# A masked graph layer stack on Trainium2: adjacency pieces stored as closed blocks, block rows 1 to 7 loaded whole

**Trace summary.** One profiled execution on the slowest core, in us unless ns is written; L12 is line 12 of the kernel. 1 busy time (PEld: TensorE's weight loads), 2 busy tenths in 40 slices (PEclk: granted clock), 3 DMA queues, 4 the chain that ended last, 5 costly groups with the idle time before them and its releaser, 6 DMA issues.

```text
span 203.8 us, 3047 instructions; the slowest of 8 cores (194.1 to 203.8 us)
## 1 busy us (share of the span) xinstructions
PE 160.0 (78%) x848; PEld 72.3 (35%) x848; DVE 101.3 (50%) x385; ACT 54.8 (27%) x137; POOL 46.2 (23%) x47
## 2 busy tenths in 40 slices
PE   0362227575498859999999999999999999999930
PEld 0330002212354334553553334343334344446620
DVE  2926381971776159863627203445403544505773
ACT  0573213243267635983111001111001011011000
POOL 2035310340524335235033000303000303000422
PEclk9999999579799979999999999999999999999996
DMA  4999999999899998299996000000000000000020
GB/s 97 163 284 219 232 252 233 177 245 209 250 153 216 312 339 274 67 281 301 371 344 253 2 0 0 0 3 0 0 0 0 0 3 2 0 0 3 0 77 26
DMA packets 12064, 27.46 MB, mean 135 GB/s; under 512 B 1808, under 2 KB 5136, under 8 KB 12048
## 3 DMA queue, kind: packets, MB, share of 16 engines
q1 hardware_dynamic: 12048, 27.27, 50.2%
HBM read 26.74 MB, written 0.52 MB: 134 GB/s over the span
## 4 chain that ended last, share of the span: by engine, by line
PE 60%; SPq 25%; DMA 9%; DVE 2%; issue 2%; POOLq 1%; ACT 0%; DVEq 0%; ACTq 0%
PE acc L384 38%; SPq L276 14%; SPq L274 10%; DMA k_upper<-adj_t 9%; PE acc L345 7%; PE turned L330 4%; PE gates L384 3%; PE turned L366 3%; PE acc L348 3%; PE gates L319 1%; PE turned L364 1%; POOLq L108 1%; DVE gates L622 0%; DVE k_upper L675 0%; DVE k_upper L579 0%
## 5 line engine op out<-in xcount | busy, mean ns | idle before, releaser
L384 PE MATMUL acc<-adjacency,k_upper 128*64 128x512 f32 (+1 forms) x384 | 77.2, 558 | 0.0
L384 PEld LDWEIGHTS acc<-adjacency,k_upper 128*64 128x64 f32 x384 | 27.8, 137 | 45.0 <-issue 42.7
L319 PE MATMUL gates<-u_right,u_left 128*128 128x512 bf16 (+3 forms) x40 | 16.9, 428 | 27.2 <-DVE k_upper L579 26.8
L569 DVE TENSOR_TENSOR k_upper<-k_upper,adjacency 128x512 f32<-128x512 f32 (+3 forms) x29 | 18.9, 650 | 26.8 <-DMA k_upper<-adj_t 26.8
L454 ACT ACTIVATE gates<-gates 128x512 f32<-128x512 f32 (+3 forms) x40 | 20.9, 524 | 32.3 <-PE gates L319 32.1
L547 POOL TENSOR_TENSOR rstd<-variance,minus_half 128x8 f32<-128x8 f32 (+1 forms) x7 | 12.1, 1730 | 75.4 <-DVE variance L615 71.2
L579 DVE SCALAR_TENSOR_TENSOR k_upper<-k_upper,gates 128x512 f32<-128x512 f32 (+3 forms) x40 | 23.6, 601 | 3.7 <-POOL k_upper L521 3.0
L675 DVE SCALAR_TENSOR_TENSOR k_upper<-turned,k_upper 128x64 f32<-128x64 f32 x48 | 7.5, 221 | 35.6 <-PE turned L366 35.5
L348 PE MATMUL acc<-k_upper,degree_h 128*64 128x512 f32 (+3 forms) x80 | 24.8, 620 | 0.0
L521 POOL TENSOR_TENSOR k_upper<-k_upper,adjacency 128x512 f32<-128x512 f32 x11 | 16.9, 1544 | 32.8 <-DMA k_upper<-adj_t 32.8
L461 ACT ACTIVATE adjacency<-turned 128x512 f32<-128x512 f32 (+3 forms) x36 | 18.7, 524 | 8.3 <-PE turned L330 7.8
(11 more groups left out here) (65 smaller groups left out, 121.6 us busy)
## 6 DMA issues: line engine op xcount, KB each, us to landing
adjacency<-adj SPq DMA_DIRECT2D x18, 512.0 KB, 12.1
k_upper<-adj_t SPq DMA_DIRECT2D x10, 512.0 KB, 20.3
adjacency<-adj SPq DMA_DIRECT2D x4, 448.0 KB, 12.1
adjacency<-adj SPq DMA_DIRECT2D x4, 384.0 KB, 13.1
adjacency<-adj SPq DMA_DIRECT2D x4, 320.0 KB, 12.7
adjacency<-adj SPq DMA_DIRECT2D x4, 256.0 KB, 11.3
k_upper<-adj_t SPq DMA_DIRECT2D x2, 448.0 KB, 17.2
k_upper<-adj_t SPq DMA_DIRECT2D x2, 384.0 KB, 18.3
```

The source lines that it names most:

```text
L319: nc.tensor.matmul(gates[:, u % GATES, 0:unit_cols(m, c)], ul[:, m * P:(m + 1) * P], ur[:, n0:n0 + unit_cols(m, c)], start=True, stop=True ...
L384: m = nc.tensor.matmul(acc_of(n)[a * C:(a + 1) * C, :], h[l][:, j * C:(j + 1) * C], Wt[:, j, c * CH + k0 * P:c * CH + k1 * P], start=(j == ...
L569: nc.vector.tensor_tensor(Kt[:, at:at + n], Kt[:, at:at + n], Wt[:, m, lo:lo + n], ALU.add).then_inc(summed, 1)
```

**Timings so far.**

| | us |
|---|---|
| time, three runs | 205.81, 207.08, 207.21 |
| time, median | 207.08 |
| span of the profiled execution, slowest core (6) | 203.8 |
| span of the profiled execution, fastest core (0) | 194.1 |
| PE busy | 160.0 (78% of the span) |
| DVE busy | 101.3 (50%) |
| DMA issued by the kernel | 27.27 MB in 12,048 packets |

**Reference program.**

```python
# x: (8, 2048, 64), adj: (8, 2048, 2048), all float32
h = relu(layernorm(x))
Ws = 0.5 * (adj + swapaxes(adj, -1, -2))
K = Ws * sigmoid(U @ U.T)                  # U: (2048, 16)
d = rsqrt(maximum(K.sum(-1), 1e-12))
x = x + w_scale * einsum('bnm,bmc->bnc', K * d[:, :, None] * d[:, None, :], h)
h = X = relu(layernorm(x))
for l in range(3):                         # adj is used again, transposed
    y = einsum('bji,bjd->bid', adj, h @ W[l]) + b[l] + h
    h = relu(layernorm(y) * gamma[l] + beta[l])
x = x + h
```

**Change tried.** The host stores the pieces of the adjacency one after another in two flat arrays, `upper` (each piece of `adj` followed by the same piece of `adj_t`) and `lower`, in the order in which they are loaded. Each transfer so reads one closed stretch of HBM instead of 128 stretches at a pitch of 8,192 bytes. `SPLIT_ROWS` goes from 8 to 1: only block row 0 is still loaded in two column pieces, and rows 1 to 7 come whole, one semaphore a row. The bytes are the same, and so are their places in SBUF and the instructions of the engines but for the semaphores that they wait on. The small constants are loaded as before.

```diff
--- before.py
+++ after.py
@@ -14,18 +14,33 @@
 CORES = 8
 DEG_EPS = 1e-12
 LN_EPS = 1e-5
-
-
-def adjacency_mixer(nc, x, adj, adj_t, U, w_scale, W, bias, gamma, beta, out):
+U_RANK = 16
+SPLIT_ROWS = 1
+
+
+def upper_pieces(N):
+
+    T = N // P
+    return [(m, lo, hi) for m in range(T) for lo, hi in
+            (((m * P, N // 2), (N // 2, N)) if m < SPLIT_ROWS else ((m * P, N),))]
+
+
+def lower_pieces(N):
+
+    T = N // P
+    return [(m, p * N // 2, min(m * P, (p + 1) * N // 2)) for p in range(2) for m in range(1 + p * T // 2, T)]
+
+
+def adjacency_mixer(nc, x, upper, lower, U, w_scale, W, bias, gamma, beta, out):
     fp32, bf16 = mybir.dt.float32, mybir.dt.bfloat16
     ALU = mybir.AluOpType
     ACT = mybir.ActivationFunctionType
     AX = mybir.AxisListType
 
-    N = adj.shape[0]
-    T = N // P
+    T = U.shape[1] // U_RANK
+    N = T * P
     C = x.shape[1] // T
-    R = U.shape[1] // T
+    R = U_RANK
     L = W.shape[1] // C
     CH = 512
     NC = N // CH
@@ -50,7 +65,6 @@
     NU = len(UNITS)
     FIRST = [UNITS.index((m, m // TC)) for m in range(T)]
     LAST = [UNITS.index((m, NC - 1)) for m in range(T)]
-    SPLIT_ROWS = HT
 
     def first_tile(m, c):
         return max(m, TC * c)
@@ -266,14 +280,20 @@
 
         @block.sync
         def _(sp):
+            def rows_of(src, at, w):
+                return src[at:at + P * w].rearrange("(p w) -> p w", w=w)
+
+            UPPER = upper_pieces(N)
+            LOWER = lower_pieces(N)
+
             def load_row(m, q):
 
-                lo, hi = m * P, N
-                if m < SPLIT_ROWS:
-                    lo, hi = (lo, N // 2) if q == 0 else (N // 2, N)
-                sp.dma_start(Wt[:, m, lo:hi], adj[m * P:(m + 1) * P, lo:hi]).then_inc(w_in[m][q], 16)
+                i = [j for j, piece in enumerate(UPPER) if piece[0] == m][q]
+                lo, hi = UPPER[i][1:]
+                w, src = hi - lo, sum(2 * P * (b - a) for _, a, b in UPPER[:i])
+                sp.dma_start(Wt[:, m, lo:hi], rows_of(upper, src, w)).then_inc(w_in[m][q], 16)
                 at = row_at(m) - m * P
-                sp.dma_start(Kt[:, at + lo:at + hi], adj_t[m * P:(m + 1) * P, lo:hi]).then_inc(w_in[m][q], 16)
+                sp.dma_start(Kt[:, at + lo:at + hi], rows_of(upper, src + P * w, w)).then_inc(w_in[m][q], 16)
 
             sp.dma_start(u_in, U.rearrange("p (t r) -> p t r", t=T)).then_inc(u_loaded, 16)
             sp.dma_start(xr[:, :], x).then_inc(x_in, 16)
@@ -295,7 +315,8 @@
                     sp.wait_ge(contracted[p], m + 1)
                 else:
                     sp.wait_ge(acc_done, p + 1)
-                sp.dma_start(Wt[:, m, lo:hi], adj[m * P:(m + 1) * P, lo:hi]).then_inc(lower_in[m][p], 16)
+                src = sum(P * (b - a) for _, a, b in LOWER[:LOWER.index((m, lo, hi))])
+                sp.dma_start(Wt[:, m, lo:hi], rows_of(lower, src, hi - lo)).then_inc(lower_in[m][p], 16)
 
             for p in range(2):
                 for m in range(1 + p * HT, T):
@@ -824,7 +845,13 @@
         "W": np.ascontiguousarray(np.asarray(L1_gnn_W).transpose(1, 0, 2).reshape(C, L * C)),
         "bias": np.asarray(L1_gnn_b), "gamma": np.asarray(L1_gnn_gamma), "beta": np.asarray(L1_gnn_beta),
     }
-    cores = [{"x": by_partition(x[b]), "adj": np.ascontiguousarray(adj[b]), "adj_t": np.ascontiguousarray(adj[b].T), **shared}
+    def piece_by_piece(arrays, pieces):
+
+        return np.concatenate([a[m * P:(m + 1) * P, lo:hi].reshape(-1) for m, lo, hi in pieces for a in arrays])
+
+    N = adj.shape[1]
+    cores = [{"x": by_partition(x[b]), "upper": piece_by_piece((adj[b], adj[b].T), upper_pieces(N)),
+              "lower": piece_by_piece((adj[b],), lower_pieces(N)), **shared}
              for b in range(CORES)]
     nc = build_program({n: a.shape for n, a in cores[0].items()}, cores[0]["x"].shape)
     r = run_bass_kernel_spmd(nc, cores, core_ids=list(range(CORES)))
```

**Forecast.** The prediction took the slowest core to be bound by loads up to about 80 us, then by TensorE. Two thirds of a 10 us load saving gave 207.1 - 6.5 = 200.6 us, 8 times in 10 between 191 and 208.5.

**Outcome.** Faster: a run takes 9.0% less time than it did.

| | us |
|---|---|
| time before, median of 4 runs (205.81 to 207.47) | 207.15 |
| time after, median of 4 runs (187.58 to 188.93) | 187.86 |
| ratio, 95% interval | 0.9104 (0.9061 to 0.9147) |
| span after, slowest core (7) / fastest core (0) | 187.4 / 183.8 |

The kernel is 19.3 us faster.

The account below looks back on a forecast made before the run.

Parts of the forecast that it names:

- the load of the upper triangle bounds the kernel up to about 80 us: Up to about 80 us the slowest core waits on loads at 201 to 317 GB/s; afterwards TensorE is busy nearly always.
- busy DMA engines at a low rate mean slow packets: In the load stage, engines 94 to 100% busy at 201 to 317 GB/s show slow packets, not a lack of requests.
- at 275 GB/s the 17.9 MB take 65 us, 10 us less: Upper load on the slowest core: rate rises from a mean of 238 to an estimated 275 GB/s, saving 10 us.
- two thirds of the load's saving reach the end, 6.5 us: End of the kernel: TensorE must do the same work in less time, so 6.5 of the 10 us are gained.
- way to slower: Load stage: all 8 cores set the rate; coarser arrival starves TensorE and lowers its clock; 211 us; slower by over 1%: 0.14.
- longer packets and fewer issues in rows 1 to 7 help the rate: Rows 1 to 7: packets up to 7.7 KB instead of at most 4 KB, and fewer issues, help raise the rate.
- the coarser arrival costs little: Rows 1 to 7 loaded whole: about 4 us delay for a row's first units, made up while loads are the limit.
- the load of the lower triangle hides either way: Lower triangle's load: hidden behind TensorE's work before and after the change; no size given.

**Why the prediction was wrong.**

The main cause of the gain of 19.3 us (207.15 to 187.86 us) is the row pitch of 8,192 bytes, which closed blocks take away from the loads of the upper triangle. With the closed blocks and rows 1 to 7 still in halves the kernel took 185.9 us, and 205.4 us before the change on that chip. With 64 unused columns behind each row, a pitch of 8,448 bytes and no block closed, it took 189.9 us against the same 205.4, and at 12,288 bytes 185.6 us against 204.9.

- Step: the load of the upper triangle bounds the kernel up to about 80 us; busy DMA engines at a low rate mean slow packets. Right. With the engines as busy as before the rate of the slowest core from 35 to 50 us went from 210 to 331 GB/s, the packets of core 6 in the first 50 us went from 286 to 204 ns for every 4,096 bytes, and TensorE was busy nearly all the time from about 50 us on instead of 80.
- Step: at 275 GB/s the 17.9 MB take 65 us, 10 us less. This is the first step that failed: the size of the rate. From the third to the 13th slice the page after has 299 to 347 GB/s, 324 in the mean, and at that rate 17.9 MB take 55 us, 20 us less than the 75. The forecast gave no row for its 275. It is the mean of the fastest core from 5 to 65 us before (256, 268, 270 and 306 GB/s in four stretches), but that core suffered from the pitch as well: from 5 to 20 us it went from 256 to 304 GB/s. The kernel before held the better guide: the two best slices of the lower triangle's load have 371 and 344 GB/s. The Trainium skill, HBM Reference, Specifications (TRN2), puts a core's share at about 358 GB/s when both cores of a pair stream; by that rule the ceiling stood above 275. The trace after, with 324 in the mean, agrees with it, though single slices of 5 us go above, as the 371 before the change shows.
- Step: two thirds of the load's saving reach the end, 6.5 us, as the core that gets its loads soonest ends only 9.7 us before the slowest. The second step that failed. Core by core the upper load became 9.8 to 20.2 us shorter and the span 10.0 to 19.8 us shorter; in the mean 14.5 of 15.3 us, or 0.95, reached the end. TensorE had 30.6 us of idle time in the 75 us of the slowest core, room for work that comes sooner. The spread between cores was no bound on what the disturbance cost, since the fastest core was slowed too: it ended at 194.1 us before and 183.8 us after, the slowest one, at 203.8 us before, at 184.0. The rate is the larger of the two errors: with it right and the share at two thirds the sum gives 193.8 us, with the whole of the forecast's own 10 us it gives 197.1 us.
- TensorE's clock stood in the forecast only as part of a way to slower, and it moved the other way. On the slowest core of each kernel the granted clock was 0.77 to 0.89 from 35 to 80 us before and 1.00 after, and TensorE's busy time fell from 160.0 to 154.8 us. The gain needs no term of its own for this, since the 15.3 us of the load already cover the 14.5 us that the spans lost.
- Step: longer packets and fewer issues in rows 1 to 7 help the rate; the coarser arrival costs little. The first half is wrong for the change as made: closed blocks with halves took 185.9 us, and closed upper blocks with rows 1 to 7 whole 186.1 us, side by side on one chip. The second half is right. At the old pitch whole rows alone took 194.5 us against 205.4 us, 5.4% less, so they do help where the pitch is at work; whether by longer packets or by reading slow and fast parts together isn't told apart. With packets of at most 4 KB a pitch of 12,288 bytes gave all that was to be had.
- Step: the load of the lower triangle hides either way. Right: with only the upper pieces closed, 186.1 us.
- The way to slower, a rate set by all 8 cores together whatever the layout, did not happen up to 324 GB/s a core.

Why this pitch is slow is shown only in part. It isn't that two arrays meet: with `adj` read in the place of `adj_t` the kernel took 205.1 us, and 205.2 with both. It isn't half-row pieces as such: block row 8, half a row at 8,192 bytes, ran at 355 GB/s, and row 0's left half at 163. With the halves of `adj_t` swapped, so that the two streams are in different halves of a row, it took 190.9 us; at a pitch of 16,384 bytes 201.2 us against 204.9. So certain pieces, read by 128 rows at this pitch, are slow, and reading others together with them helps; that this hangs on their place in HBM is likely and not shown. The Trainium skill, DMA: Bandwidth & Descriptors, Latency and other measured facts, reports low rates of HBM copies at row pitches that are large powers of two, from 512 KiB up, cured by 4 KiB of padding or by contiguous tiles but not by 192 bytes, and infers channels that the streams of the partitions hit in step. These runs agree with the cure, by padding of 4,096 bytes (185.6 us) and by closed blocks (187.9 us), and with the power of two, already at 8,192 and 16,384 bytes. Padding of 256 bytes gave most of the gain here (189.9 us). The inference they neither prove nor rule out. Which places are slow, and whether it takes several cores loading at once, stays open: no run had one core loading alone.

**What to carry to other kernels.**

When DMA engines are busy all the time and the rate jumps between 150 and 370 GB/s at packets of one size, look at where the rows lie in HBM before looking at packet sizes: pad the row pitch or store the pieces closed. For the rate to expect, take the best steady stretch of the same kernel and not its fastest core, since all cores may be slowed alike. When the engine that does the final work has idle time throughout the load stage, count nearly the whole saving of the load (here 14.5 of 15.3 us), as long as that idle time lasts: after the change TensorE works 31.2 of the 32 us from 48 to 80 us.

**What the runs showed of the hardware.**

- Blocks of 128 rows at a pitch of 8,192 bytes were read at 141 to 372 GB/s a core, in the mean of the cores, depending on which block and half it was, and alike in two kernels. The surest pair is block row 0: 163 GB/s in its left half, 372 in its right. At 12,288 bytes the same five pieces had 292 to 355 GB/s.
- A pitch of 12,288 bytes was as good as closed blocks (185.6 and 185.9 us), 8,448 bytes a little less so (189.9 us), 16,384 bytes nearly as bad as 8,192 (201.2 us against 204.9).
- The size of a piece did not matter in closed blocks: halves of 0.125 to 1 MB for both arrays and whole rows of up to 1.9 MB both gave about 290 to 340 GB/s in block rows 0 to 13, with the next pieces always queued behind them.
